# Context of a cross-attention block: f16 parts made before the transpose instead of after it, and the step loop written out

## What was changed

ACT casts the context as it was loaded (f32, context rows on partitions) to f16, POOL subtracts to get the low part, both into one tile of 2 x 384 columns. PE transposes it in six f16 blocks of 128 into an f16 view of the same PSUM bank, and one ACT copy brings all of it to SBUF. DVE takes no part. The cast is made three blocks ahead of the scores, the transposes and the copy two ahead as before. The context is loaded without the second copy of its last 64 columns; the weights of keys and values have three row chunks instead of two, and their f32 form shares memory with the probabilities. The number of matmuls for keys and values is the same. All steps are written out. Three buffers move into memory of weights that are used up.

```diff
 def run_steps(engine, step):
-    for t in range(3):
-        step(t)
-    with engine.Fori(3, T - 1) as t:
-        step(t, True)
-    for t in range(T - 1, T + 3):
+    for t in range(T + 3):
         step(t)
...
 # PE
             def context_transposed(t, b):
-                pe.wait_ge(sem(f"ctx_in{b}"), 32 * (t + 1))
-                need(pe, sem("hi_done"), n)
-                need(pe, sem("lo_done"), 2 * n)
+                pe.wait_ge(sem("hi_done"), n + 1)
+                pe.wait_ge(sem("lo_done"), n + 1)
+                need(pe, sem("ct_ready"), n)
                 for j in range(2):
-                    nc.tensor.transpose(p_ct[:, P * j:P * j + P], ctx_s[:, b, j, 0:P], ident[:, :])
-                for j in range(2):
-                    last = nc.tensor.transpose(p_ct[:, 256 + P * j:256 + P * j + P], ctx_s[:, b, j, P:], ident[:, :])
+                    for k in range(3):
+                        at = 384 * j + P * k
+                        last = nc.tensor.transpose(p_ct16[:, at:at + P], c_16[:, par, j, P * k:P * k + P], ident16[:, :])
...
             def keys(t, b):
-                pe.wait_ge(sem("hi_done"), n + 1)
-                pe.wait_ge(sem("lo_done"), 2 * n + 2)
+                pe.wait_ge(sem("ct_ready"), n + 1)
...
 # ACT
             def context_high(t, b):
+                act.wait_ge(sem(f"ctx_in{b}"), 16 * (t + 1))
+                need(act, sem("ct_done"), n - 1)
+                copy(c_16[:, par, :, 0:CC], ctx_s[:, b, :, :]).then_inc(sem("hi_done"), 1)
+
+            def context_taken(t, b):
                 act.wait_ge(sem("ct_done"), n + 1)
                 need(act, sem("v_done"), n - 1)
-                copy(c_hi[:, par, :, :], p_ct[:, :].rearrange("p (j n) -> p j n", j=4)).then_inc(sem("hi_done"), 1)
+                copy(c_t[:, par, :, :, :].rearrange("p j k n -> p (j k n)"), p_ct16[:, 0:768]
+                     ).then_inc(sem("ct_ready"), 1)
...
             context_high(0, 0)
-            act.wait_ge(sem("wk_in"), 48)
-            act.wait_ge(sem("wv_in"), 48)
+            context_high(0, 1)
+            act.wait_ge(sem("wk_in"), 64)
+            act.wait_ge(sem("wv_in"), 64)
             copy(wkv_hi[:, :, :], wkv32[:, :, :], W_UP).then_inc(sem("wkv_split"), 1)
+            context_taken(0, 0)
...
                     if part == 4 and next2:
-                        context_high(*next2)
+                        context_taken(*next2)
+                    if part == 4 and next3:
+                        context_high(*next3)
...
 # DVE
-            def context_low(t, b):
-                v.tensor_tensor(c_lo[:, par, :, :], p_ct[:, 0:256].rearrange("p (j n) -> p j n", j=2),
-                                c_hi[:, par, 0:2, :], ALU.subtract).then_inc(sem("lo_done"), 1)
-                v.tensor_tensor(c_hi[64:P, par, 2:4, :], p_ct[64:P, 256:512].rearrange("p (j n) -> p j n", j=2),
-                                c_hi[64:P, par, 2:4, :], ALU.subtract).then_inc(sem("lo_done"), 1)
...
 # POOL
+            def context_low(t, b):
+                pool.wait_ge(sem("hi_done"), n + 1)
+                g_.tensor_tensor(c_16[:, par, :, CC:], ctx_s[:, b, :, :], c_16[:, par, :, 0:CC], ALU.subtract
+                                 ).then_inc(sem("lo_done"), 1)
...
+                    if part == 4 and next3:
+                        context_low(*next3)
```

More of the change, by code:

```diff
@@ L173, in block_kernel @@
         wq = sb("wq", [P, 2, C])
-        wkv32 = sb("wkv32", [P, 4, C])
-        wkv_hi = sb("wkv_hi", [P, 4, C], F16)
-        wkv_lo = sb("wkv_lo", [P, 4, C], F16)
+        prob_raw = sb("prob_raw", [P, 2 * G * M])
+        prob = prob_raw[:, :].rearrange("p (q g n) -> p q g n", q=2, g=G)
+        wkv32 = prob_raw[:, 0:6 * C].rearrange("p (k n) -> p k n", k=6)
+        wkv_hi = sb("wkv_hi", [P, 6, C], F16)
+        wkv_lo = sb("wkv_lo", [P, 6, C], F16)
         wo = sb("wo", [P, 2, C])
@@ L230, in block_kernel @@
         qbd_lo = sb("qbd_lo", [P, 2, TB, A, S], F16)
-        ctx_s = sb("ctx_s", [P, TB, 2, CC + KR])
+        ctx_s = sb("ctx_s", [P, TB, 2, CC])
         mask_u8 = sb("mask_u8", [B, M], U8)
@@ L234, in block_kernel @@
         mask_b = sb("mask_b", [P, TB, M], BF16)
-        c_hi = sb("c_hi", [P, 2, 4, P], F16)
-        c_lo = sb("c_lo", [P, 2, 2, P], F16)
+        c_16 = sb("c_16", [P, 2, 2, 2 * CC], F16)
+        c_t = sb("c_t", [P, 2, 2, 3, P], F16)
         k_hi = sb("k_hi", [P, 2, 2, M], F16)
@@ L241, in block_kernel @@
         neg_max = sb("neg_max", [P, G])
-        prob = sb("prob", [P, 2, G, M])
         sums = sb("sums", [P, TB, G])
@@ L302, in block_kernel @@
         f_rstd = sb("f_rstd", [P, 1])
-        f_xn = sb("f_xn", [P, C])
+        f_xn = qkvff_n[:, 2, :]
         f_hi = sb("f_hi", [P, 2, P], F16)
@@ L308, in block_kernel @@
         h_lo = w1_t[:, 4:8, :].rearrange("p k (i n) -> p (k i) n", i=2)
-        x2b = sb("x2b", [P, C])
-        y_out = sb("y_out", [P, C])
+        x2b = qkvff_n[:, 1, :]
+        y_out = qkvff_n[:, 0, :]
         p_ct = ps("p_ct", [P, 512])
@@ L318, in block_kernel @@
         p_r = ps("p_r", [P, 1024])
+        p_ct16 = p_ct.bitcast(F16)
         r0, r1 = p_r[:, 0:512], p_r[:, 512:1024]
@@ L333, in load_kv_weights @@
             engine.dma_start(wkv32[0:64, i + 1, :], d[w][P:CC, :]).then_inc(sem(f"{w}_in"), 16)
-            engine.dma_start(wkv32[64:P, i + 1, :], d[w][P:CC, :]).then_inc(sem(f"{w}_in"), 16)
+            engine.dma_start(wkv32[64:P, i + 1, :], d[w][0:64, :]).then_inc(sem(f"{w}_in"), 16)
+            engine.dma_start(wkv32[:, i + 2, :], d[w][64:CC, :]).then_inc(sem(f"{w}_in"), 16)
         def bank_of(job):
@@ L352, in load_context @@
                 n = 4 * t + b
[L353 to L356, removed]
+                need(sp, sem("lo_done"), n - 3)
+                sp.dma_start(ctx_s[:, b, :, :], d["ctx"][n, 0:MF, :].rearrange("(j p) c -> p j c", p=P)
+                             ).then_inc(sem(f"ctx_in{b}"), 16)
             def load_mask(t, b):
@@ L370, in _ @@
             load_context(0, 0)
-            load_kv_weights(sp, "wv", 2)
+            load_kv_weights(sp, "wv", 3)
             sp.dma_start(last_n[:, :], d["ctx"][:, MF, :]).then_inc(sem("last_in"), 16)
@@ L459, in context_transposed @@
             def context_transposed(t, b):
-                n = 4 * t + b
-                pe.wait_ge(sem(f"ctx_in{b}"), 32 * (t + 1))
-                need(pe, sem("hi_done"), n)
-                need(pe, sem("lo_done"), 2 * n)
+                n, par = 4 * t + b, b % 2
+                pe.wait_ge(sem("hi_done"), n + 1)
+                pe.wait_ge(sem("lo_done"), n + 1)
+                need(pe, sem("ct_ready"), n)
+                if n == 0:
+                    pe.wait_ge(sem("ident16_ready"), 1)
                 for j in range(2):
-                    nc.tensor.transpose(p_ct[:, P * j:P * j + P], ctx_s[:, b, j, 0:P], ident[:, :])
-                for j in range(2):
-                    last = nc.tensor.transpose(p_ct[:, 256 + P * j:256 + P * j + P], ctx_s[:, b, j, P:], ident[:, :])
+                    for k in range(3):
+                        at = 384 * j + P * k
+                        last = nc.tensor.transpose(p_ct16[:, at:at + P], c_16[:, par, j, P * k:P * k + P], ident16[:, :])
                 last.then_inc(sem("ct_done"), 1)
@@ L471, in keys @@
                 n, par = 4 * t + b, b % 2
-                pe.wait_ge(sem("hi_done"), n + 1)
-                pe.wait_ge(sem("lo_done"), 2 * n + 2)
-                if isinstance(t, int) and n == 0:
+                pe.wait_ge(sem("ct_ready"), n + 1)
+                if n == 0:
                     pe.wait_ge(sem("wkv_split"), 2)
@@ L479, in keys @@
                     c = slice(P * m, P * m + P)
[L480 to L484, removed]
+                    mm(o, wkv_hi[:, 0, c], c_t[:, par, :, 0, :], start=True, stop=False)
+                    mm(o, wkv_lo[:, 0, c], c_t[:, par, :, 0, :], start=False, stop=False)
+                    mm(o, wkv_hi[:, 1, c], c_t[:, par, :, 1, :], start=False, stop=False)
+                    mm(o, wkv_lo[:, 1, c], c_t[:, par, :, 1, :], start=False, stop=False)
+                    last = mm(o, wkv_hi[:, 2, c], c_t[:, par, :, 2, :], start=False, stop=True)
                 last.then_inc(sem("k_done"), 1)
@@ L491, in values @@
                     o = p_kv[:, 256 * j:256 * j + 256]
[L492 to L496, removed]
+                    mm(o, c_t[:, par, j, 0, :], wkv_hi[:, 3, :], start=True, stop=False)
+                    mm(o, c_t[:, par, j, 0, :], wkv_lo[:, 3, :], start=False, stop=False)
+                    mm(o, c_t[:, par, j, 1, :], wkv_hi[:, 4, :], start=False, stop=False)
+                    mm(o, c_t[:, par, j, 1, :], wkv_lo[:, 4, :], start=False, stop=False)
+                    last = mm(o, c_t[:, par, j, 2, :], wkv_hi[:, 5, :], start=False, stop=True)
                 last.then_inc(sem("v_done"), 1)
@@ L798, in _ @@
                 mm(r1[:, B * m:B * m + B], wkv32[0:64, 1, P * m:P * m + P], last_t[0:64, 1, :], start=False, stop=True)
```

(29 more changed lines are left out.)

## The program it belongs to

```python
x = x + xattn(layernorm(x), ctx_768, mask, Wq, Wk, Wv, Wo)   # x (32, 32, 256), ctx_768 (32, 257, 192)
x = x + attn(layernorm(x), ...)
x = x + ffn(layernorm(x), ...)

def xattn(x, context, mask, Wq, Wk, Wv, Wo):     # 16 heads of 16
    q, k, v = x @ Wq, context @ Wk, context @ Wv  # Wk, Wv: (192, 256)
    scores = where(mask, q k^T / 4, -max)         # per head, 257 context rows
    return (softmax(scores) v) @ Wo
```

## Baseline

| what | before |
|---|---|
| time, median of 3 runs (lowest to highest) | 429.17 us (429.14 to 429.73) |
| the profiled execution's own time; its span | 430.6 us; 428.8 us |
| busy: PE, DVE, ACT, POOL | 81%, 72%, 54%, 50% of the span |
| granted PE clock, mean of the span | 0.944 |
| chain that ended last: PE, DVE, issue, ACT, POOL | 31%, 20%, 19%, 18%, 9% |
| one step of the loop (starts of the query variance on POOL, 198.71 and 242.17 us) | 43.46 us |

### Profiler output for the unedited kernel

One profiled execution on the slowest core, in us unless ns is written; L12 is line 12 of the kernel. 1 busy time (PEld: TensorE's weight loads), 2 busy tenths in 40 slices (PEclk: granted clock), 3 DMA queues, 4 the chain that ended last, 5 costly groups with the idle time before them and its releaser, 6 DMA issues.

```text
span 428.8 us, 12436 instructions
## 1 busy us (share of the span) xinstructions
PE 345.6 (81%) x4084; PEld 270.2 (63%) x4084; DVE 307.8 (72%) x918; ACT 230.7 (54%) x602; POOL 214.6 (50%) x366
## 2 busy tenths in 40 slices
PE   2988779878898889898989898989898887575545
PEld 1656557656676777676767676867676666354424
DVE  2347997887889698969896988698969894543421
ACT  2248747548554955495558555855586558013102
POOL 2040393446275637564755475556554546336432
PEclk9969889989899999999999999999999999679967
DMA  6297491112111211121112111211100000000000
GB/s 175 71 316 177 101 207 35 33 32 57 33 32 33 57 33 34 44 57 31 31 43 55 31 31 43 55 31 31 43 19 15 14 2 2 14 0 2 15 0 13
DMA packets 41734, 21.90 MB, mean 51 GB/s; under 512 B 21376, under 2 KB 40800, under 8 KB 41696
## 3 DMA queue, kind: packets, MB, share of 16 engines
q1 hardware_dynamic: 41392, 21.15, 19.3%
q10 hardware_dynamic: 304, 0.26, 0.2%
HBM read 20.30 MB, written 1.10 MB: 50 GB/s over the span
## 4 chain that ended last, share of the span: by engine, by line
PE 31%; DVE 20%; issue 19%; ACT 18%; POOL 9%; DMA 1%; DVEq 1%; ACTq 1%; POOLq 1%; SPq 0%
ACT w_n L907 4%; DVE o_raw L1091 3%; ACT prob L871 3%; DVE k_lo L1037 3%; ACT p_hi L847 3%; ACT L871 2%; PE p_kv L492 2%; PE p_pt L523 2%; POOL qbd_hi L1431 2%; DVE p_lo L1037 1%; PE p_r L704 1%; POOL qbd_lo L1431 1%; PE p_r L628 1%; DVE st L1209 1%; PE p_r L714 1%
## 5 line engine op out<-in xcount | busy, mean ns | idle before, releaser
L871 ACT ACTIVATE prob<-sm,neg_max 128x257 f32<-128x257 f32 x128 | 63.8, 506 | 0.1
L1037 DVE SCALAR_TENSOR_TENSOR p_lo<-p_pt,p_hi 128x512 f16<-128x512 f32 x64 | 44.0, 688 | 22.0 <-ACT p_hi L847 21.6
L847 ACT ACTIVATE p_hi<-p_pt 128x512 f16<-128x512 f32 x64 | 38.1, 595 | 35.4 <-PE p_pt L523 35.3
L1069 DVE CUSTOM_DVE_ANT_0 sm<-p_s,mask_b 128x257 f32<-128x257 f32 x128 | 48.9, 420 | 0.8 <-PE p_s L510 0.5
L523 PE MATMUL p_pt<-ident,prob 128*128 128x128 f32 x256 | 39.7, 278 | 1.4 <-DVE p_lo L1037 1.1
L847 ACT ACTIVATE v_s<-p_kv 128x512 f16<-128x512 f32 x32 | 19.3, 602 | 27.9 <-PE p_kv L496 27.9
L540 PE MATMUL p_o<-v_s,p_hi 128*128 128x64 f16 x256 | 30.5, 197 | 1.4 <-DVE p_lo L1037 1.2
L523 PEld LDWEIGHTS p_pt<-ident,prob 128*128 128x128 f32 x256 | 28.7, 142 | 3.7 <-issue 2.1
L541 PE MATMUL p_o<-v_s,p_hi 128*128 128x64 f16 x256 | 30.2, 196 | 0.0
L542 PE MATMUL p_o<-v_s,p_lo 128*128 128x64 f16 x256 | 30.2, 196 | 0.0
L1415 POOL TENSOR_TENSOR o_sum<-o_raw,last_pv 128x128 f32<-128x128 f32 x16 | 7.3, 455 | 45.5 <-DVE o_raw L1091 36.0
(11 more groups left out here) (222 smaller groups left out, 1212.0 us busy)
## 6 DMA issues: line engine op xcount, KB each, us to landing
ctx_s<-in_ctx SPq DMA_DIRECT2D x32, 192.0 KB, 2.8
mask_b<-mask_dram SPq DMA_DIRECT2D x32, 64.2 KB, 3.1
ctx_s<-in_ctx SPq DMA_DIRECT2D x32, 64.0 KB, 2.8
w_n<-in_w SPq DMA_DIRECT2D x2, 1024.0 KB, 9.2
qkvff_n<-in_qkvff SPq DMA_DIRECT2D x1, 1280.0 KB, 6.2
xq<-in_x SPq DMA_DIRECT2D x8, 128.0 KB, 2.8
xr<-in_x SPq DMA_DIRECT2D x8, 128.0 KB, 3.0
out<-y_out SPq DMA_DIRECT2D x8, 128.0 KB, 2.7
```

The source lines that it names most:

```text
L847: return nc.scalar.activation(o, i, ACT.Copy, scale=scale)
L871: nc.scalar.activation(prob[:, par, g, :], sm[:, g, :], ACT.Exp, bias=neg_max[:, g:g + 1], scale=-1.0, accum_out=sums[:, b, g:g + 1]).then ...
L1037: return v.scalar_tensor_tensor(out=o, in0=x, scalar=scale, in1=high, op0=ALU.mult, op1=ALU.subtract)
L1069: v.tensor_tensor_reduce(sm[:, g, :], p_s[half][:, 0:M], mask_b[:, b, :], -(HD ** -0.5), HUGE, ALU.add, ALU.min, neg_max[:, g:g + 1]).then ...
```

## Expected

No engine was taken as full; in-order lists wait on one another, above all TensorE and ScalarE on VectorE. 429 - 9 (eight steps of about 1.1 us) - 3 (loop) + 2 (start) = 419 us, range 408 to 430 us.

## Timing with the edit

The edit cost 4.2% of the run time.

The changed kernel takes 447.70 us (median of 4 runs, 446.48 to 448.16) against 429.31 us before: 1.042 times as long, interval 1.040 to 1.0445, or 18.4 us more. Forecast were 419 us, and less time. Every ratio leaves out runs that took over 1.5% longer than the fastest of the same kernel; that concerns two of the four runs of the last experiment.

A forecast was written before the change was run, and what follows sets the result against it.

The forecast's parts named there:

- The step that failed: GpSimd's list: a subtraction of 384 columns, about 1.0 us, 4 us a step, one block earlier than needed; no loss charged.
- VectorE's relief: VectorE in each block: two subtractions of 0.84 us removed, 3.4 us a step, half of it counted as won.
- ScalarE's extra work: ScalarE in each step: new cast and larger copy, 2.8 us a step, a fifth of it counted as lost.
- The rival named in the prediction: ScalarE's work delays exponentials by full 2.8 us in eight steps, TensorE holds the step: 442 us; chance of slower 0.14.
- GpSimd's busy time: GpSimd in each step: subtraction of about 1.0 us against 0.73 us for 256 columns, 4 us a step; nothing charged.
- The written-out loop: Loop steps: register waits become constant ones; some 3 us expected back of TensorE's 6.7 us gaps ahead of the scores.
- The start: ScalarE at the start waits for the second context block before splitting the weights; 2 us charged.

The follow-up runs named there:

- the last experiment: One more GpSimd subtraction of 384 columns per block from the third on, added to the kernel with loop written out and VectorE's subtractions removed: median 430.68 us, ratio 0.9936.

## Looking back

### Why the prediction was wrong

**The main cause.** The subtraction on GpSimd waits for ScalarE's cast and, standing ahead of other work in GpSimd's in-order list, holds that work up. With the subtraction moved two slots later in that list, and the same work on every engine, the time fell from 1.0422 to 1.0123 of the time before, by 12.8 us (give or take 3). That is the largest single term of a loss of 18.4 us, and about 10 us of it arose in the start and the first two steps. There the held-up work was the comparisons for the ternary weights (the first started at 56.2 us instead of 51.0) and, behind them, the copies of the queries that TensorE's scores wait for.

**The step that failed.** The prediction said of GpSimd's new work "one block earlier than it is needed" and charged nothing for it. That is slack for the consumer, TensorE, and TensorE indeed waited for it only once, for the first block at the start. What the instruction does to its own engine was not asked: what stands behind it in the list, and when its input comes. The input is a cast that ScalarE makes at the end of its slot, after copies that wait for TensorE; so an instruction of 0.93 us held GpSimd idle for up to 7.8 us, 67 us in all, not all of which cost time. That GpSimd was busy for only 25.4 of 42 us was read as room, but idle time is room only where nothing ready stands behind a wait.

**VectorE's relief: right direction, size wrong.** Half of the 3.4 us per step was counted as won, 1.7 us and 13.6 us in all. Taking the subtractions out of the kernel with the written-out loop shortened the step by 1.0 us (42.84 to 41.86) and the time by 4.1 us. The half was read from one block in which TensorE waited for VectorE, and from the statement that TensorE and ScalarE wait above all for VectorE. For ScalarE the waits of the kernel before say otherwise: from 160 to 320 us it waited 47 us for TensorE and 13 us for VectorE.

**ScalarE's extra work: right.** A fifth of 2.8 us per step was charged, 0.56 us; a copy of the same cost (0.74 us a block) added alone lengthened the step by 0.64 us and the time by 5.2 us. The rival named in the prediction, that this work costs its full 2.8 us a step and TensorE holds the step, is not what happened; that its 442 us lie nearer to the measured time is chance.

**GpSimd's busy time: left out.** Even without the wait for the cast, a subtraction of the same size added alone lengthened a step in the middle of the kernel by 0.65 us. By eight steps that is an estimate of 5 us; the timed runs put it at 6 us, roughly. In the same step VectorE's instructions that ran beside the subtraction took 0.7 us longer; whether that is the way by which it costs time is not shown.

**The written-out loop: gain right, place wrong.** 3 us were forecast from shorter gaps ahead of the scores. The kernel before with only the loop written out was 5.0 us faster, of which the four steps of the former loop make 0.6 us each, while those gaps only went from 6.7 to 6.1 us over four steps. Which part of the loop cost the time was not isolated.

**The start: right cause, size open.** 2 us were charged for ScalarE waiting on the second context block before it splits the weights. With the order turned round as well, so that both orders are mended, the kernel with the moved subtraction gained 4.3 us. The keys come behind that split, as does the transfer of the next layer's weights, which the change had issued at 24.2 us instead of 20.7. But the profiled executions show only 2.0 us of the gain by 112 us, and the rest in steps with different granted clocks, so 2 to 4 us is what can be said.

**The sum.** From 429.3 us: 5.0 us less for the loop, 4.1 less for VectorE, 5.2 more for ScalarE's work, about 5.2 more for GpSimd's, 4.3 for the start and 12.8 for the wait come to 447.7 us, the time measured. Four of these terms are differences between neighbouring kernels of one series and had to lead from end to end; what tests the sum are ScalarE's and GpSimd's, 10.4 us together, where the two kernels between which they lie are 10.1 us apart (431.1 us for the change with both orders mended, 421.1 us for the old kernel with its loop written out and without VectorE's subtractions). Each term is known to some 3 us, so the exact closing is chance; but no large term is missing. Parts of the change that were not run alone, such as the moved buffers and the six transposes, leave nothing that is clear of this noise.

**The clock.** Some of the loss goes with a lower granted clock, and none of the terms is free of it. It was 0.922 to 0.931 in the four runs of the changed kernel and 0.940 to 0.952 in the 13 runs of the kernel before that were taken with the experiments. Ten runs of one and the same kernel, the one with both orders mended, go from 429.3 us at 0.948 to 433.6 us at 0.923; by that slope it is an estimate of 3 to 4 of the 18.4 us. What lowered it is not shown.

**What is left.** With both orders mended the change takes 1.003 times the time before, and it is slower by 6 us than the old kernel with its loop written out (431.1 against 425.1 us). In a step in the middle of the kernel ScalarE is busy 2.3 us longer and GpSimd 3.5 us longer than in that one, and VectorE 3.0 us shorter.

### What to carry to other kernels

When work moves to an engine with idle time, look up what stands behind its new place in that engine's list and when its input arrives, not only when its output is needed; put it behind an instruction that already waits for something later. Price a relief by taking the work out in an experiment, or by the waits over all blocks, since one block with a visible wait isn't the average. And when a change has several parts, time the harmless-looking one alone: here the written-out loop by itself, at 0.988 of the time before, was the better change.

### What the runs showed of the hardware

An engine far from full still costs time in a chain of in-order lists: 0.65 us of step for 2.6 us more on an engine (ScalarE) that was busy 27 us of 42.

A VectorE instruction can take longer while GpSimd works: a scaling of 256 f32 columns took 0.87 us beside a subtraction on GpSimd and 0.35 us without it.

Some GpSimd instructions between 53 and 65 us take about 1 us more than their like: in the changed kernel a product of 2 columns 1.14 us beside 0.23 for its neighbour, and a comparison 3.84 us beside 2.85; in the kernel before a product of 2 columns 1.15 us beside 0.21, and both comparisons about 2.86. What causes it was not tried.
